# The copy of the transposed gate products out of PSUM, handed from VectorE to ScalarE in an expert stage

## The chip, the cores and the metric

The kernel runs on one core of a Trainium2 chip. The metric is the device time of one execution in microseconds; the median of a few executions counts. In the text a core's engines are TensorE (PE in the rows), VectorE (DVE), ScalarE (ACT), GpSimd (POOL) and SyncE (SP).

## The reference

Two stages follow each other on 4 × 512 tokens of 512 numbers. The first sends each token, by its id, through one of four small gated networks. The second, which is the one that the change touches, is a mixture of 32 experts with 8 experts for each token:

```
logits = x @ wg.T
scores = softmax(logits);  weights, idx = top_k(scores, 8);  weights /= sum(weights)
xs = x[t_s]                       # rows sorted by expert
g = ragged_dot(xs, w1, group_sizes)
u = ragged_dot(xs, v1, group_sizes)
h = silu(g) * u                   # 192 columns
ys = ragged_dot(h, w2, group_sizes)
out = zeros.at[t_s].add(ys * w_s[:, None])
```

The result is x plus tanh(gate) times this, after a layer norm.

## The kernel before

The 16,384 pairs of a token and an expert are sorted by expert and cut into tiles of 128 rows, each of one expert; 148 tiles are worked on. Products are taken in split precision: each operand is kept as a high and a low 16-bit part, and three products replace one.

One tile t of the expert stage goes through these steps:

1. GpSimd gathers its 128 rows (`gather_h`).
2. TensorE transposes them (`transpose_h`, L763, 8 transposes), and VectorE copies the result out of PSUM (`hT_out`, L1132, tile `xT`).
3. TensorE forms gate and value products (`up`, L657, 12 matmuls).
4. ScalarE takes silu of one half (L574, tile `sil`). VectorE multiplies by the other half and by the slot's gate (L1159, tile `hid`, called `th` in the rows since it shares that memory). ScalarE writes the high part (L579, `hhl`, called `guhl`), VectorE the low part (L1163, L1164).
5. TensorE transposes these gate products (`transpose_hid`, L784, 3 transposes) into bank 4 or 7, and the copy out of PSUM (`hidT_out`, L1148, tile `hidT`, called `guT`) makes them operands.
6. TensorE multiplies by w2 (`down`, L794 to L799, 5 matmuls). ScalarE copies the result out (`y_out`, L566, called `cstage`, and the list of rows `s_i`, L567), and GpSimd adds the rows to the output in memory (`add_rows`, L468).

The steps are software-pipelined. In step t, TensorE runs `up(t)`, `transpose_h(t+2)`, `down(t-2)`, `transpose_hid(t-1)`, in this order. So `down(t-1)`, in step t+1, waits for `hidT_out(t-1)` of step t (semaphore `s_hxe`, "hidT_ready"). `s_hx` ("hidT_done") says that the three transposes are finished.

Every engine runs a loop whose body is a group of four steps. At the head of a group each engine loads a word from on-chip memory that tells for four tiles which expert they belong to, and whether a tile has weights to split. The first tile of an expert has: while it is worked on, the next expert's weights, already in on-chip memory, are split into high and low parts in five pieces. ScalarE writes the high piece (`split_high`, L559), VectorE then the low one (`split_low`, L1125), which waits for the high one (`s_whi`, "weights_high"). TensorE waits for the low pieces only when it comes to the next expert.

Order on the engines is the order of the code. On VectorE a step is: L1159, `hT_out(t+2)`, L1163, L1164, `hidT_out(t-1)`, and, where there is a split, five low pieces. On ScalarE: L574, high piece 0, L579, high pieces 1 and 2, `y_out(t-2)`, high pieces 3 and 4.

Of the kernel before, what the change touches and what calls it, by code (L numbers as in the profile page):

```python
# [22 lines left out]
ACT = mybir.ActivationFunctionType  # L23
AX = mybir.AxisListType.X

P = 128
# [51 lines left out]
def at_least(eng, sem, value):  # L78

    if not (isinstance(value, int) and value <= 0):  # L80
        eng.wait_ge(sem, value)


def program(nc, x, itok, ctx4, g_x, g_f, wg, w1, v1, w2, out):
# [4 lines left out]
    with ExitStack() as ctx:  # L89
        def sb(name, shape, dt=F32):  # L90
            return ctx.enter_context(nc.sbuf_tensor(name, shape, dt))

        def sem(names):
            got = [ctx.enter_context(nc.semaphore(n)) for n in names.split()]
            return got if len(got) > 1 else got[0]
# [118 lines left out]
        t_words = sb("t_words", [1, 4, ML // 4], I32)  # L214
# [17 lines left out]
        hidT = guT[:, 0:6 * P].rearrange("p (t n) -> p t n", t=2)  # L232
# [10 lines left out]
        th_ = [tg, bank[7][:, :].bitcast(BF16)]  # L243
# [24 lines left out]
        s_sil, s_a, s_hh, s_hl, s_hx, s_hxe, s_md, s_y = sem("silu_done hid_done hid_high hid_low hidT_done hidT_ready md_done y_ready")  # L268
# [47 lines left out]
        def m_rounds(eng, step, words=None):  # L316
            def group(t):
                word = None if words is None else eng.value_load(words[0:1, dyn(t.n // 4 if t.i is None else t.i + t.c // 4, 1)],  # L318
                                                                 min_val=0, max_val=2 ** 30 - 1)
                for k in range(4):  # L320
                    step(t.plus(k), word, k)

            n = eng.value_load(m_groups[0:1, 0:1], min_val=0, max_val=(MT - M_PEEL) // 4)
            for t in range(0, M_PEEL, 4):
                group(At(None, t))
            with eng.Fori(0, n) as i:
                group(At(i, M_PEEL, 4))
            return At(n, M_PEEL, 4)

        def field(word, k):  # L330

            return (word >> (5 * k)) & 31
# [157 lines left out]
        def _(act):  # L490
# [64 lines left out]
            def split_high(e, n):  # L555

                act.wait_ge(s_win, e * 80 + 80)
                at = slice(n * WP, (n + 1) * WP)
                act.activation(wsp[:, dyn(e % SLOTS, 1), 0, at], wst[:, dyn(e % 2, 1), at], ACT.Copy).then_inc(s_whi, 1)  # L559

            def y_out(t):
                act.wait_ge(s_md, t.plus(1).n)

                if t.i is not None or t.n >= 4:
                    act.wait_ge(s_add[t.mod(4)], t.uses(4) * 16)
                act.activation(ysb[:, t.mod(4)], py[t.mod(2)][:, :], ACT.Copy).then_inc(s_y, 1)  # L566
                act.activation(s_i[:, t.mod(4):t.mod(4) + 1], m_row[:, dyn(t.n, 1)], ACT.Copy).then_inc(s_si, 1)  # L567

            def m_step(t, word, k):
                def part(t, split):  # L570

                    act.wait_ge(s_mu, t.plus(1).n)
                    at_least(act, s_a, t.n)
                    act.activation(sil[:, :], pu[t.mod(2)][:, 0:F], ACT.Silu).then_inc(s_sil, 1)  # L574
                    split(0)

                    act.wait_ge(s_a, t.plus(1).n)
                    at_least(act, s_hx, t.plus(-1).n)
                    act.activation(hhl[:, t.mod(2), 0:F], hid[:, t.mod(2)], ACT.Copy).then_inc(s_hh, 1)  # L579
                    split(1)  # L580
                    split(2)
                    if t.i is not None or t.n >= 2:
                        y_out(t.plus(-2))
                    split(3)
                    split(4)

                e = field(word, k)
                with act.If(e):
                    part(t, lambda n: split_high(e, n))
                with act.Else():  # L590
                    part(t, lambda n: None)
# [13 lines left out]
            slot_groups(act, ids, 0, SORT_GROUPS)  # L605
            act.wait_ge(s_eready, 1)
            end = m_rounds(act, m_step, t_words[:, 1])
            y_out(end.plus(-2))
            y_out(end.plus(-1))


# [210 lines left out]
        def _(dve):  # L822
# [299 lines left out]
            def split_low(e, n):  # L1122
                dve.wait_ge(s_whi, e * WPART + (n + 1))
                at = slice(n * WP, (n + 1) * WP)
                dve.tensor_tensor(wsp[:, dyn(e % SLOTS, 1), 1, at], wst[:, dyn(e % 2, 1), at], wsp[:, dyn(e % SLOTS, 1), 0, at],  # L1125
                                  ALU.subtract).then_inc(s_wlo, 1)

            def hT_out(t):
                b = t.mod(2)
                dve.wait_ge(s_htx, t.plus(1).n)  # L1130
                at_least(dve, s_mu, t.plus(-1).n)
                dve.tensor_copy(hT[:, b], tp[b]).then_inc(s_hte, 1)  # L1132

                dve.wait_ge(s_hrow[t.mod(4)], (t.uses(4) + 1) * 16)
                at_least(dve, s_a, t.plus(-1).n)
                at_least(dve, s_gw, t.n)
                dve.scalar_tensor_tensor(gw_all[:, :], iota_f[:, 0:E], t_exp[:, dyn(t.n, 1)],
                                         hrow_w[:, t.mod(4), D:ROW // 2].bitcast(F32), ALU.is_equal, ALU.mult,
                                         accum_out=gw[:, b:b + 1]).then_inc(s_gw, 1)

                r = t.mod(4)
                dve.tensor_copy(g_i[:, r:r + 1], m_row[:, dyn(t.plus(4).n, 1)]).then_inc(s_gi, 1)

            def hidT_out(t):
                b = t.mod(2)
                dve.wait_ge(s_hx, t.plus(1).n)
                at_least(dve, s_md, t.plus(-1).n)
                dve.tensor_copy(hidT[:, b], th_[b][:, 0:3 * P]).then_inc(s_hxe, 1)  # L1148

            def m_step(t, word, k):  # L1150
                def part(t, split):

                    b = t.mod(2)
                    n = t.plus(1).n

                    dve.wait_ge(s_gw, n)
                    dve.wait_ge(s_sil, n)
                    dve.wait_ge(s_mu, n)
                    dve.scalar_tensor_tensor(hid[:, b], sil[:, :], gw[:, b:b + 1], pu[b][:, F:GU], ALU.mult, ALU.mult).then_inc(s_a, 1)  # L1159
                    hT_out(t.plus(2))  # L1160

                    dve.wait_ge(s_hh, n)
                    dve.tensor_tensor(hhl[:, b, F:F + F2], hid[:, b, P:F], hhl[:, b, P:F], ALU.subtract)  # L1163
                    dve.tensor_tensor(hhl[:, b, F + F2:3 * P], hid[:, b, 0:P], hhl[:, b, 0:P], ALU.subtract).then_inc(s_hl, 1)  # L1164
                    if t.i is not None or t.n >= 1:
                        hidT_out(t.plus(-1))
                    for c in range(WPART):
                        split(c)

                e = field(word, k)  # L1170
                with dve.If(e):
                    part(t, lambda c: split_low(e, c))
                with dve.Else():
                    part(t, lambda c: None)
# [3 lines left out]
            dve.wait_ge(s_eready, 1)  # L1178
            hT_out(At(None, 0))
            hT_out(At(None, 1))  # L1180
            end = m_rounds(dve, m_step, t_words[:, 1])
            hidT_out(end.plus(-1))


_INS = ["x", "itok_BxS_13_99985", "ctx_2048", "g_xattn", "g_ffn", "L0_ffn_wg", "L0_ffn_w1", "L0_ffn_v1", "L0_ffn_w2"]
# [16 lines left out]
```

## Time and profile before

| | |
|---|---|
| median of 3 executions | 830.15 us (829.02 to 834.67) |
| the profiled execution | 829.35 us |
| its span, first to last instruction | 827.6 us |
| mean granted TensorE clock, as a share of 2.4 GHz | 0.95 |
| TensorE busy | 727.4 us (88%) |
| VectorE busy | 561.4 us (68%) |
| ScalarE busy | 418.0 us (51%) |
| GpSimd busy | 527.6 us (64%) |

The times are of whole executions; the span is what the rows cover, and the profiled execution has 1.75 us around it. Busy time is a share of the whole span and mixes the stages: the expert stage is the part from about 300 us to the end. A row of the timeline gives the start, the duration, the engine, the source line, the operation with output and input tiles, and how many instructions were merged; brackets give the engine's idle time just before it and who ended it.

### The profile page before, as it was taken

How to read it: one execution, taken by the hardware profiler on the slowest of the kernel's cores; microseconds unless marked ns; L12 is line 12 of the kernel's file. 1: busy time of each engine (PE TensorE's matmuls, PEld its weight loads, DVE VectorE, ACT ScalarE, POOL GpSimd, SP SyncE). 2: the span in 40 equal slices, each digit the busy share in tenths (PEclk: the TensorE clock that was granted, in tenths of full speed). 3: DMA queues.
4: the chain of work that ended last, by engine and by line, in shares of the span. 5: the costliest groups of instructions: out<-in, count | busy, mean ns of one | idle time of the engine just before them, and what ended most of it. 6: DMA issues, size and time to landing. Idle time of an engine off the chain costs nothing.

```text
span 827.6 us, 24613 instructions
## 1 busy us (share of the span) xinstructions
PE 727.4 (88%) x5313; PEld 460.8 (56%) x5407; DVE 561.4 (68%) x1909; ACT 418.0 (51%) x983; POOL 527.6 (64%) x454
## 2 busy tenths in 40 slices
PE   5699999953559889999999999999999999999991
PEld 4456566642436556566655666566666666666650
DVE  8568888888947457666766666656676676666650
ACT  3567777743634345445545544544454454445430
POOL 1568888870033576677666676777677666677762
PEclk9899999975769999999999999999999999999996
DMA  6713322320046798999899989999989998998873
GB/s 218 211 59 105 117 102 93 117 93 27 1 145 145 171 224 202 245 227 216 197 239 237 207 206 201 231 218 244 208 207 251 226 218 198 218 247 160 151 143 50
DMA packets 84705, 144.34 MB, mean 174 GB/s; under 512 B 8864, under 2 KB 41632, under 8 KB 84672
## 3 DMA queue, kind: packets, MB, share of 16 engines
q0 software_dynamic: 38272, 97.20, 53.7%
q1 hardware_dynamic: 46400, 46.76, 17.7%
q8 instruction: 13, 0.21, 0.1%
q14 instruction: 20, 0.16, 0.1%
HBM read 94.32 MB, written 49.61 MB: 174 GB/s over the span
## 4 chain that ended last, share of the span: by engine, by line
PE 52%; issue 5%; DMA 5%; ACT 2%; DVE 1%; DVEq 1%; ACTq 1%; POOL 0%; POOLq 0%
PE bank L657 28%; PE bank L763 6%; PE bank L795 4%; PE bank L799 3%; PE bank L798 3%; PE bank L796 3%; DMA out_rows<-cstage,s_i 3%; PE bank L784 2%; DMA xg<-table,g_i 2%; PE bank L794 2%; ACT wsp L559 2%; DVEq L318 1%; DVE guT L1148 0%; DVE wsp L1125 0%; ACTq L559 0%
## 5 line engine op out<-in xcount | busy, mean ns | idle before, releaser
L468 POOL DMA_INDIRECT out_rows<-cstage,s_i x148 | 240.9, 1627 | 136.5 <-ACT s_i L567 52.1
L657 PE MATMUL bank<-wsp,xT 128*128 x1776 | 315.2, 328 | 6.3 <-issue 6.2
L657 PEld LDWEIGHTS bank<-wsp,xT 128*128 128x128 f16 x1776 | 168.5, 98 | 104.6 <-issue 10.1
L455 POOL DMA_INDIRECT xg<-table,g_i x152 | 152.3, 1002 | 100.2 <-DVE g_i L1118 43.4
L1159 DVE SCALAR_TENSOR_TENSOR th<-sil,gw,bank 128x192 f32<-128x192 f32 x148 | 61.2, 413 | 187.8 <-ACT sil L574 181.1
L574 ACT ACTIVATE sil<-bank 128x192 f32<-128x192 f32 x148 | 48.4, 327 | 158.2 <-PE bank L657 152.1
L579 ACT ACTIVATE guhl<-th 128x192 bf16<-128x192 f32 x148 | 53.6, 362 | 109.9 <-DVE th L1159 109.9
L1132 DVE COPY xT<-bank 128x1024 f16<-128x1024 f16 x150 | 102.5, 684 | 9.2 <-PE bank L763 9.2
L566 ACT ACTIVATE cstage<-bank 128x512 f32<-128x512 f32 x148 | 87.2, 589 | 34.5 <-PE bank L799 34.3
L763 PE MATMUL bank<-id_h,xg 128*128 128x128 f16 x1200 | 93.2, 221 | 12.5 <-DMA xg<-table,g_i 12.5
L1125 DVE TENSOR_TENSOR wsp<-wst,wsp (+1 forms) x160 | 99.1, 685 | 0.1
L763 PEld LDWEIGHTS bank<-id_h,xg 128*128 128x128 f16 x1200 | 80.5, 99 | 33.2 <-DMA xg<-table,g_i 8.5
L559 ACT ACTIVATE wsp<-wst (+1 forms) x160 | 92.5, 618 | 0.9
L795 PE MATMUL bank<-wsp,guT 128*128 x148 | 56.3, 381 | 6.1 <-issue 1.3
L784 PEld LDWEIGHTS bank<-id_b,guhl 128*128 128x128 bf16 x444 | 37.3, 98 | 35.0 <-issue 0.3
L1148 DVE COPY guT<-bank 128x384 bf16<-128x384 bf16 x148 | 51.8, 350 | 7.0 <-PE bank L784 6.7
L796 PE MATMUL bank<-wsp,guT 128*128 x148 | 56.3, 381 | 0.0
L798 PE MATMUL bank<-wsp,guT 128*128 x148 | 56.3, 381 | 0.0
L799 PE MATMUL bank<-wsp,guT 128*128 x148 | 56.3, 381 | 0.0
L657 PE MATMUL bank<-CT,xT 128*128 x220 | 52.5, 386 | 3.8 <-ACT xT L527 3.4
L657 PE MATMUL bank<-CT,guT 128*128 x216 | 51.7, 379 | 2.3 <-ACT guT L519 1.7
L784 PE MATMUL bank<-id_b,guhl 128*128 128x128 bf16 x444 | 49.1, 220 | 0.0
(216 smaller groups left out, 992.5 us busy)
## 6 DMA issues: line engine op xcount, KB each, us to landing
wst<-in_L_ffn_w SPq DMA_DIRECT2D x32, 384.0 KB
wst<-in_L_ffn_v SPq DMA_DIRECT2D x32, 384.0 KB
wst<-in_L_ffn_w SPq DMA_DIRECT2D x32, 256.0 KB
wst<-in_L_ffn_w SPq DMA_DIRECT2D x64, 128.0 KB
cstage<-in_ctx SPq DMA_DIRECT2D x4, 1024.0 KB, 6.7
xg<-table,g_i POOLq DMA_INDIRECT x152
out_rows<-cstage,s_i POOLq DMA_INDIRECT x148
xg<-in_x,x_from POOLq DMA_INDIRECT x22, 3.8
```

What stands on the lines that cost most here:

```text
L455: pool.indirect_dma_start(hrow_w[:, r], None, table, bass.IndirectOffsetOnAxis(ap=g_i[:, r:r + 1], axis=0))\
L468: pool.indirect_dma_start(out, bass.IndirectOffsetOnAxis(ap=s_i[:, r:r + 1], axis=0), ysb[:, r], None, compute_op=ALU.add).then_inc(s_add[ ...
L559: act.activation(wsp[:, dyn(e % SLOTS, 1), 0, at], wst[:, dyn(e % 2, 1), at], ACT.Copy).then_inc(s_whi, 1)
L566: act.activation(ysb[:, t.mod(4)], py[t.mod(2)][:, :], ACT.Copy).then_inc(s_y, 1)
L657: mm_ = pe.matmul(dst, lhs[:, (part * KD + k) * P:(part * KD + k + 1) * P], weights(w, k), start=first and k == 0 and (part, w) == (0, 0), ...
L763: last = pe.transpose(tp[b][:, c * P:(c + 1) * P], hrow[:, t.mod(4), c * P:(c + 1) * P], id_h[:, :])
L784: last = pe.transpose(th_[b][:, c * P:(c + 1) * P], hhl[:, b, c * P:(c + 1) * P], id_b[:, :])
L795: pe.matmul(py[b][:, :], a, w2_(P, 1, 0), start=False, stop=False)
L796: pe.matmul(py[b][:, :], lo, w2_(P, 0, 0), start=False, stop=False)
L798: pe.matmul(py[b][:, :], c, w2_(P, 0, 1), start=False, stop=False)
L1125: dve.tensor_tensor(wsp[:, dyn(e % SLOTS, 1), 1, at], wst[:, dyn(e % 2, 1), at], wsp[:, dyn(e % SLOTS, 1), 0, at], ALU.subtract).then_inc( ...
L1132: dve.tensor_copy(hT[:, b], tp[b]).then_inc(s_hte, 1)
```

## The change

`hidT_out` is taken from VectorE's stream and put into ScalarE's, in every step, behind `y_out(t-2)` and ahead of high pieces 3 and 4. It is the same copy with the same waits and the same signal; the operation is ScalarE's activation Copy instead of VectorE's copy. The last one, behind the loop, stands on ScalarE between the last two `y_out`.

```diff
+            def hidT_out(t):
+                b = t.mod(2)
+                act.wait_ge(s_hx, t.plus(1).n)
+                at_least(act, s_md, t.plus(-1).n)
+                act.activation(hidT[:, b], th_[b][:, 0:3 * P], ACT.Copy).then_inc(s_hxe, 1)
...
                     if t.i is not None or t.n >= 2:
                         y_out(t.plus(-2))
+                    if t.i is not None or t.n >= 1:
+                        hidT_out(t.plus(-1))
                     split(3)
                     split(4)
...
             y_out(end.plus(-2))
+            hidT_out(end.plus(-1))
             y_out(end.plus(-1))
...
                     dve.tensor_tensor(hhl[:, b, F + F2:3 * P], hid[:, b, 0:P], hhl[:, b, 0:P], ALU.subtract).then_inc(s_hl, 1)
-                    if t.i is not None or t.n >= 1:
-                        hidT_out(t.plus(-1))
                     for c in range(WPART):
                         split(c)
```

On ScalarE, in the loop's fourth step and its branch with a split, this stood in a row before, from the wait for `down` on (`cstage` is the copy of `y_out`, `wsp` a high piece; ISA rows set registers or wait):

```order
L565 ISA [waits md_done]
L566 ACTIVATE cstage<-bank 128x512 [waits added1]
L567 ISA
L567 ACTIVATE s_i<-m_row 128x1
L559 ISA [waits weights_in]
L559 ACTIVATE wsp<-wst 128x512
```

and this stands there now:

```order
L565 ISA [waits md_done]
L566 ACTIVATE cstage<-bank 128x512 [waits added1]
L567 ISA
L567 ACTIVATE s_i<-m_row 128x1
L573 ACTIVATE guT<-bank 128x384 [waits md_done,hidT_done]
L559 ISA [waits weights_in]
L559 ACTIVATE wsp<-wst 128x512
```

The copy of 128 × 384 has come between the list of rows and high piece 3, with its two waits.

On VectorE, in the same branch, this stood from the low part of the gate products to the first low piece of the weights before:

```order
L1164 TENSOR_TENSOR guhl<-th,guhl 128x128
L1146 REGISTER_ALU
L81 REGISTER_ALU [waits hidT_done]
L1148 COPY guT<-bank 128x384 [waits md_done]
L1123 ISA
L1125 ISA [waits weights_high]
L1125 ISA
L1125 TENSOR_TENSOR wsp<-wst,wsp 128x512
```

and this stands there now:

```order
L1167 TENSOR_TENSOR guhl<-th,guhl 128x128
L1132 ISA
L1134 ISA [waits weights_high]
L1134 ISA
L1134 TENSOR_TENSOR wsp<-wst,wsp 128x512
```

The copy and the wait for the three transposes are gone from between them. TensorE's, GpSimd's and SyncE's instructions are as before.

## Rows read from the trace of the kernel before

**Rows 1.** Waits of 310 to 827 us: total us, times, longest us.

```profile
PE bank L794 <- DVE guT L1148: 8.2, 10, 1.2
...
PE bank L657 <- issue: 5.5, 9, 0.6
...
PE bank L795 <- issue: 1.1, 4, 0.3
```

**Rows 2.** Timeline of one step without a split, up to the next step's transposes.

```profile
505.89 0.61 PE L763 MATMUL bank<-id_h,xg 128*128 128x128 f16 x8
506.17 0.33 ACT L574 ACTIVATE sil<-bank 128x192 f32<-128x192 f32 x1 [1.43 <-PE bank L657]
506.33 0.38 PE L794 MATMUL bank<-wsp,guT 128*128 x1
...
507.41 0.33 PE L784 MATMUL bank<-id_b,guhl 128*128 128x128 bf16 x3
...
507.58 2.11 PE L657 MATMUL bank<-wsp,xT 128*128 x12
507.69 0.60 ACT L566 ACTIVATE cstage<-bank 128x512 f32<-128x512 f32 x1 [0.22 <-PE bank L799]
...
508.11 0.34 DVE L1148 COPY guT<-bank 128x384 bf16<-128x384 bf16 x1
508.19 0.19 ACT L567 ACTIVATE s_i<-m_row 128x1 int32 x1
...
509.53 0.61 PE L763 MATMUL bank<-id_h,xg 128*128 128x128 f16 x8
```

**Rows 3.** Timeline of ScalarE in the next step, with a split, and behind it.

```profile
512.54 0.19 ACT L567 ACTIVATE s_i<-m_row 128x1 int32 x1
512.63 1.14 ACT L559 ACTIVATE wsp<-wst  x2
...
516.30 0.19 ACT L567 ACTIVATE s_i<-m_row 128x1 int32 x1
```

**Rows 4.** Timeline of VectorE in the same stretch.

```profile
511.73 0.35 DVE L1148 COPY guT<-bank 128x384 bf16<-128x384 bf16 x1
512.02 3.10 DVE L1125 TENSOR_TENSOR wsp<-wst,wsp  x5
515.03 0.41 DVE L1159 SCALAR_TENSOR_TENSOR th<-sil,gw,bank 128x192 f32<-128x192 f32 x1
...
516.53 0.35 DVE L1148 COPY guT<-bank 128x384 bf16<-128x384 bf16 x1
```

**Rows 5.** Timeline around a split in the last step of a group.

```profile
493.50 1.14 ACT L559 ACTIVATE wsp<-wst  x2
...
496.80 0.41 DVE L1159 SCALAR_TENSOR_TENSOR th<-sil,gw,bank 128x192 f32<-128x192 f32 x1 [0.81 <-issue]
...
497.68 0.61 PE L763 MATMUL bank<-id_h,xg 128*128 128x128 f16 x8
...
498.30 0.35 DVE L1148 COPY guT<-bank 128x384 bf16<-128x384 bf16 x1
...
499.04 0.39 PE L794 MATMUL bank<-wsp,guT 128*128 x1 [0.75 <-DVE guT L1148]
...
502.24 0.61 PE L763 MATMUL bank<-id_h,xg 128*128 128x128 f16 x8
```

**Rows 6.** Timeline where a group of steps begins late on TensorE.

```profile
413.87 0.35 DVE L1148 COPY guT<-bank 128x384 bf16<-128x384 bf16 x1
...
416.62 2.12 PE L657 MATMUL bank<-wsp,xT 128*128 x12 [0.60 <-issue]
```

**Rows 7.** ScalarE's groups by form: count, busy us, mean ns, idle before.

```profile
L566 ACT ACTIVATE cstage<-bank 128x512 f32<-128x512 f32 x148 | 87.2, 589 | 34.5 <-PE bank L799 34.3
...
L519 ACT ACTIVATE guT<-bank 128x1024 bf16<-128x1024 bf16 x19 | 19.3, 1017 | 0.4 <-PE bank L700 0.4
```

**Rows 8.** Timeline of GpSimd at the end of the program.

```profile
813.06 1.55 POOL L468 DMA_INDIRECT out_rows<-cstage,s_i  x1 [4.13 <-DMA out_rows<-cstage,s_i]
```

More of the change, by code:

```diff
@@ L1142, in hT_out @@
                 dve.tensor_copy(g_i[:, r:r + 1], m_row[:, dyn(t.plus(4).n, 1)]).then_inc(s_gi, 1)
[L1144 to L1148, printed above, removed]
             def m_step(t, word, k):
@@ L1180, in _ @@
             hT_out(At(None, 1))
-            end = m_rounds(dve, m_step, t_words[:, 1])
-            hidT_out(end.plus(-1))
+            m_rounds(dve, m_step, t_words[:, 1])
 _INS = ["x", "itok_BxS_13_99985", "ctx_2048", "g_xattn", "g_ffn", "L0_ffn_wg", "L0_ffn_w1", "L0_ffn_v1", "L0_ffn_w2"]
```

## The prediction

> **What bounds the kernel now.** I read the waits of the expert stage first, then the timeline of single steps. In a step without a split [rows 2] TensorE is the engine without a gap: transposes at 505.89, `down` from 506.33, the three transposes of the gate products at 507.41, the next `up` at 507.58, the next transposes at 509.53, so 3.64 us a step. VectorE and ScalarE wait for it. So the 350 ns that leave VectorE, 148 times or 51.8 us, are worth nothing by themselves. What TensorE loses shows in the waits [rows 1]: `down` waits for the copy `hidT` ten times (two of them at the program's end), a new group's `up` starts 0.6 us late nine times, and four times `down` is late by under 0.3 us.
>
> Placing these on the timeline, all 21 inside the loop follow a split, and the kind is set by the place of the split in its group of four steps. Of 28 splits in the steady part, 8 fall on the last step of a group, 7 on the first, 9 on the second, 4 on the third. The last gives the long wait of `down`, the second the late `up`, the third the 0.3 us, the first nothing. A step with a long wait takes 502.24 − 497.68 = 4.56 us [rows 5], 0.92 over the 3.64; a late `up` costs 0.78 (3.71 against a deadline of 2.93, below), a short wait 1.1 / 4 = 0.27 [rows 1]. 8 × 0.92 + 9 × 0.78 + 4 × 0.27 = 15.5 us is all that the hand-over of `hidT` costs now. The question is whether ScalarE hands it over sooner or later, against two deadlines. I count from the start of a step's transposes (L763).
>
> - First deadline, for `down`: `hidT` ends at 498.30 + 0.35 = 498.65, and `down` follows at 499.04, 0.39 later [rows 5]. Undelayed, `down` starts at 3.64 + 0.44 of the next step, so `hidT` must be ready by 3.69.
> - Second deadline, where the step after next opens a group: `hidT` ends at 414.22, and the group's first `up` runs at 416.62, 2.40 later, though TensorE had idled only 0.60 us [rows 6]. TensorE's instruction stream, held at the wait for `hidT`, has `down`, three transposes, the jump back and the load of the word still to get through. The same 2.40 stands between the two in the other eight. Undelayed, that `up` starts at 1.69 + 3.64 = 5.33 [rows 2], so `hidT` must be ready by 2.93.
>
> **The price of the copy on ScalarE.** No row shows this copy of 384 columns. Silu of 192 columns out of PSUM takes 0.33 us [rows 2], the y copy of 512 takes 589 ns, and one of 1024 16-bit columns 1017 ns [rows 7]. From the last two, 0.836 ns a column, 384 come to 482 ns; I take 0.48. The bounds are the neighbours, 0.33 and 0.60. The instruction behind a y copy starts at 508.19, 0.10 before the copy ends [rows 2], so I let this one hold the engine for 0.38 us.
>
> The Trainium skill ("ScalarE: Activation LUTs", What ACT_TABLE_LOAD costs) gives 186 ns + 0.833 ns a column for an activation with immediate scale and bias, and 93 ns of overlap. For 512 columns that is 612 ns where the row has 589; for 384 an estimate of 506 ns, by which the sum below would be about 0.9 us larger. The row decides.
>
> **Steps without a split.** VectorE starts the copy at 2.22 and ends it at 2.56. ScalarE starts its y copy at 1.80 and the list of rows at 2.30 [rows 2]; what follows that starts 0.09 later [rows 3]. The transposes are finished at 1.85, so the new wait holds nothing up. The copy runs from 2.39 to 2.87: 0.31 later than now, yet 0.06 ahead of the second deadline and far ahead of the first. Silu of the next step is not due before 3.92. So it costs nothing, by a cover of 0.06 us at the 21 group starts (34 in the loop, less those 9 + 4 that come out late anyway).
>
> **The split step itself.** ScalarE reaches the list of rows at 512.54, 3.01 into the step [rows 3], so the copy runs from 3.10 to 3.58 instead of ending at 2.55 on VectorE [rows 4]. That is 0.11 ahead of the first deadline. It misses the second by 0.65 where the split is the third step of its group, 4 times; TensorE is then late enough to hide the 0.27 that those lose a step later. 4 × (0.65 − 0.27) = **+1.5 us**.
>
> **Behind the split.** High pieces 3 and 4 move 0.38 later and end at 4.62 instead of 4.24. VectorE's low pieces can begin at 2.20, where its copy stood, instead of 2.49 [rows 4]. Unhindered, the next product L1159 would run 0.29 earlier. But low piece 3 needs high piece 3, now finished at 3.48 + 0.62 = 4.10; with 0.15 for the signal it starts at 4.25, piece 4 at 4.85, and L1159 at 5.45 instead of 5.50. From L1159 to the end of `hidT` VectorE takes 516.88 − 515.03 = 1.85 [rows 4]; ScalarE takes 516.30 − 515.03 = 1.27 to the list of rows [rows 3, 4], + 0.09 + 0.48 = 1.84. `hidT` ends now at 516.88, 3.71 into its step (509.53 + 3.64 = 513.17), 0.78 past the second deadline; it comes 0.06 earlier, still 0.72 past it. 9 × 0.06 = **−0.5 us**. Where VectorE's gain goes is thus plain: it waits for ScalarE's last pieces.
>
> **A split in the last step of a group.** Here L1159 waits at VectorE's own jump back: it starts at 496.80, 0.81 idle, 2.16 after the last high piece ended at 493.50 + 1.14 [rows 5]. I take it as TensorE's 2.40 is taken: VectorE's stream is held at the wait for the last high piece, and reaches the next group a fixed time after that. Then L1159 moves with the high piece, 0.38 later, and so do `hidT` and `down`. 8 × 0.38 = **+3.0 us**.
>
> The Trainium skill ("Perfetto Trace Analysis", Sequencer-only Instruction) has an instruction of the sequencer wait for its semaphore inside the sequencer, while one for an engine is pushed on and waits in a queue. The wait for a high piece stands on a sequencer row of the order, which speaks for that reading and against the first rival; no row shows the sequencer itself.
>
> **The end of the program.** The copy of the last tile now stands behind a y copy, and `down` there comes some 0.5 us later. The last two additions of rows wait for their predecessors in memory, the first of them 4.13 us [rows 8], so this costs nothing.
>
> **Sum.** 1.5 − 0.5 + 3.0 = +4.0 us. From the profiled execution's 829.35 that is 833.4; it lies 0.8 under the median of the runs, against which it is 834.2. I say **834**. At 0.33 us for the copy (and 0.15 less of the engine) the last-step term falls by 8 × 0.30, the second by about 1.4, the third by 0.6: −0.4, so 829.8. At 0.60 each late hand-over grows: 8 × 0.24 + 9 × 0.24 + 4 × 0.12, and all 21 group starts lose 0.06: +9.8, so 840.
>
> **Rivals.**
> 1. VectorE's jump back is counted from its own last low piece (0.81 behind its end), not from the wait. Then the last-step term is 8 × −0.06 = −0.5 instead of +3.0, and the sum +0.5: **830.7**. For it: the rows fit both. Against it: TensorE's stream plainly runs ahead of its engine.
> 2. Slower: the cover of 0.06 at the ordinary group starts is gone, because the copy or its start on ScalarE is longer than I take it. Each 0.1 us costs 21 × 0.04 there and 0.1 × 38 behind splits (8 and 9 count double, 4 once); beyond 0.06 the total rises by 59 × the excess. From a copy of about 0.57 us on it is over 1%; at 0.60, **840**. For it: the margin is small, and the y copy is that long. Against it: two rows on either side give 0.48.
> 3. Faster: with 51.8 us off VectorE the hand-over behind splits meets both deadlines and all 15.5 us come back: **814.7**. It needs `hidT` 0.7 earlier there, where the rows give 0.06, and VectorE's free 0.29 would not do even without ScalarE's delay.
>
> **How the numbers follow.** Forecast 0.60, first rival 0.20, second 0.15, third 0.05. The range leaves out the third and the tail of the second: 828 to 840. Within 1% (8.3 us, about what a measurement of this kernel can tell from no change) lie the first rival and nearly all of the forecast, 0.78; slower by more are the second and the forecast's end, 0.17; faster by more the third, 0.05.
>
> **What the changed profile would show.** The copy on ScalarE at 0.48 us, starting 0.09 behind the list of rows. Groups of steps that begin late on TensorE 13 times (9 + 4) at 0.5 to 0.7 us idle; `down` waiting for ScalarE's copy 8 times in the loop, each about 0.4 longer than now; the four short waits gone; steps without a split still 3.64. VectorE's L1159 behind a last-step split at 6.8 into the step if the wait counts, at 6.35 if its own end does. I am wrong if ordinary steps grow, or if the copy behind a split ends before 3.5.

## The result, and the profile after

The changed kernel takes 836.17 us (median of 20 executions, 831.20 to 841.48) against 830.17 for the kernel before (20 executions). The ratio is 1.0075, with an interval of 1.006 to 1.009: about 6.2 us slower, 5.0 to 7.5. The span of the profiled execution is 833.2 us, 5.6 more than before.

The page's first part shows that the copies moved. VectorE went from 561.4 to 525.5 us of busy time, ScalarE from 418.0 to 474.3. TensorE's 733.5 cannot be set against the 727.4 before: both profiles have 5407 weight loads, but the one before has only 5313 matmul rows where this one has 5406, since some matmul records are missing from it.

```profile
PE 733.5 (88%) x5406; PEld 462.7 (56%) x5407; DVE 525.5 (63%) x1761; ACT 474.3 (57%) x1131; POOL 521.7 (63%) x454
```

The page's part on the costliest groups has the new copy (count, busy us, mean ns, idle before it). It takes 481 ns, where the prediction worked out 482 from [rows 7]:

```profile
L573 ACT ACTIVATE guT<-bank 128x384 bf16<-128x384 bf16 x148 | 71.1, 481 | 0.0
```

The waits of the expert stage, which answer to [rows 1] (total us, times, longest us):

```profile
PE bank L803 <- ACT guT L573: 11.3, 10, 1.5
...
PE bank L666 <- issue: 7.0, 9, 0.8
DVE wsp L1134 <- ACT wsp L559: 6.3, 24, 0.3
...
PE bank L666 <- DVE wsp L1134: 1.9, 4, 0.5
```

TensorE's first row is the wait of `down` for the copy, ten times as before but 3.1 us more in sum. The four short waits of `down` are gone, and in their place a group's `up` comes late four more times (the last row). The third row is new: VectorE's low pieces wait for ScalarE's high pieces.

The timeline of a step without a split, against [rows 2]:

```profile
420.25 0.61 PE L772 MATMUL bank<-id_h,xg 128*128 128x128 f16 x8
...
422.65 0.48 ACT L573 ACTIVATE guT<-bank 128x384 bf16<-128x384 bf16 x1
```

The copy runs from 2.40 to 2.88 into the step, 0.05 ahead of the second deadline of 2.93. These steps still take 3.64.

The timeline of a split on the second step of a group and of the step behind it, against [rows 3, 4, 6]. The split step starts at 408.38:

```profile
410.58 1.89 DVE L1134 TENSOR_TENSOR wsp<-wst,wsp  x3
...
411.48 0.48 ACT L573 ACTIVATE guT<-bank 128x384 bf16<-128x384 bf16 x1
...
411.85 1.14 ACT L559 ACTIVATE wsp<-wst  x2
...
412.02 0.61 PE L772 MATMUL bank<-id_h,xg 128*128 128x128 f16 x8
...
412.75 1.29 DVE L1134 TENSOR_TENSOR wsp<-wst,wsp  x2 [0.28 <-ACT wsp L559]
...
412.89 0.32 ACT L580 ACTIVATE sil<-bank 128x192 f32<-128x192 f32 x1
...
414.06 0.41 DVE L1162 SCALAR_TENSOR_TENSOR th<-sil,gw,bank 128x192 f32<-128x192 f32 x1
...
415.42 0.48 ACT L573 ACTIVATE guT<-bank 128x384 bf16<-128x384 bf16 x1
...
418.30 1.47 PE L666 MATMUL bank<-wsp,xT 128*128 x8 [0.78 <-issue]
```

In the split step itself the copy runs from 3.10 to 3.58, as predicted. VectorE begins its low pieces 2.20 into the step, then stands from 412.47, where high piece 3 ends (411.85 + 0.62), to 412.75. The product L1162 comes at 5.68 into the split step, where it was at 5.50 before; the copy ends at 415.90, 3.88 into its step, and the group's `up` follows 2.40 later.

The timeline of a split on the last step of a group, against [rows 5]:

```profile
496.44 1.14 ACT L559 ACTIVATE wsp<-wst  x2
...
496.61 0.61 PE L772 MATMUL bank<-id_h,xg 128*128 128x128 f16 x8
...
499.70 0.41 DVE L1162 SCALAR_TENSOR_TENSOR th<-sil,gw,bank 128x192 f32<-128x192 f32 x1 [1.07 <-issue]
...
500.28 0.61 PE L772 MATMUL bank<-id_h,xg 128*128 128x128 f16 x8
...
501.94 0.39 PE L803 MATMUL bank<-wsp,guT 128*128 x1 [1.06 <-ACT guT L573]
...
505.15 0.61 PE L772 MATMUL bank<-id_h,xg 128*128 128x128 f16 x8
```

The product follows the last high piece, which ends at 497.58, by 2.12. It is 6.73 into the split step, whose transposes were 3.64 ahead of 496.61. The step of 505.15 − 500.28 = 4.87 took 4.56 before.

The timeline of a split on the third step, which starts at 474.11:

```profile
477.21 0.48 ACT L573 ACTIVATE guT<-bank 128x384 bf16<-128x384 bf16 x1
...
480.08 2.12 PE L666 MATMUL bank<-wsp,xT 128*128 x12 [0.47 <-DVE wsp L1134]
```

The bracket names a low piece, since that was the last to be signalled. But the copy ends at 477.69, and `up` runs 2.39 later, as behind every late copy; so it is the copy that held the stream. This step takes 4.29, and the one behind it, 3.91 before, now takes 3.64.

### The profile page after: what moved, and what is told of

It is laid out like the page before. It is cut to its first block, busy times and chain, and to the rows that moved or that the text cites. A ratio compares the mean times of both kernels' runs of the same rounds, so it can differ in the third digit from the quotient of the medians.

```text
span 833.2 us, 24569 instructions
## 1 busy us (share of the span) xinstructions
PE 733.5 (88%) x5406; PEld 462.7 (56%) x5407; DVE 525.5 (63%) x1761; ACT 474.3 (57%) x1131; POOL 521.7 (63%) x454
## 4 chain that ended last, share of the span: by engine, by line
PE 55%; issue 5%; ACT 3%; DMA 3%; DVEq 1%; ACTq 1%; DVE 1%; POOL 0%; POOLq 0%
PE bank L666 29%; PE bank L772 6%; PE bank L803 3%; PE bank L808 3%; PE bank L805 3%; PE bank L807 3%; PE bank L804 3%; PE bank L793 2%; DMA xg<-table,g_i 2%; ACT wsp L559 2%; DMA out_rows<-cstage,s_i 1%; ACT guT L573 1%; DVEq L318 1%; DVE wsp L1134 0%; DVE th L1162 0%
## 5 line engine op out<-in xcount | busy, mean ns | idle before, releaser
L468 POOL DMA_INDIRECT out_rows<-cstage,s_i x148 | 235.3, 1590 | 146.8 <-ACT s_i L567 75.8
L1162 DVE SCALAR_TENSOR_TENSOR th<-sil,gw,bank 128x192 f32<-128x192 f32 x148 | 61.3, 414 | 225.5 <-ACT sil L580 216.3
L1134 DVE TENSOR_TENSOR wsp<-wst,wsp (+1 forms) x160 | 101.6, 687 | 7.6 <-ACT wsp L559 6.7
L573 ACT ACTIVATE guT<-bank 128x384 bf16<-128x384 bf16 x148 | 71.1, 481 | 0.0
L803 PE MATMUL bank<-wsp,guT 128*128 x148 | 56.5, 382 | 11.8 <-ACT guT L573 11.8
L805 PE MATMUL bank<-wsp,guT 128*128 x148 | 56.4, 381 | 0.0
L807 PE MATMUL bank<-wsp,guT 128*128 x148 | 56.4, 381 | 0.0
L808 PE MATMUL bank<-wsp,guT 128*128 x148 | 56.4, 381 | 0.0
L804 PE MATMUL bank<-wsp,guT 128*128 x148 | 56.4, 381 | 0.0
```

The lines of the kernel that those rows point to most:

```text
L468: pool.indirect_dma_start(out, bass.IndirectOffsetOnAxis(ap=s_i[:, r:r + 1], axis=0), ysb[:, r], None, compute_op=ALU.add).then_inc(s_add[ ...
L803: pe.matmul(py[b][:, :], a, w2_(P, 0, 0), start=True, stop=False)
L804: pe.matmul(py[b][:, :], a, w2_(P, 1, 0), start=False, stop=False)
L805: pe.matmul(py[b][:, :], lo, w2_(P, 0, 0), start=False, stop=False)
L807: pe.matmul(py[b][:, :], c, w2_(P, 0, 1), start=False, stop=False)
```

## The experiments

Theory: the copy itself and the two high pieces behind it each come later on ScalarE, and TensorE's deadlines behind splits are missed by so much more; VectorE's free time is worth nothing, as the last pieces hold it up. Rivals: the pieces alone are the loss (so the copy should go behind them), or the whole 15.5 us of stalls could be had by any place that is early enough. "Step" below is the time from one start of the eight transposes to the next. Each ratio is to the kernel before in runs on the same chip; the first four kernels shared one, the next four another. A ratio is not quite the quotient of the medians: for the first kernel below that would be 846.58 / 830.28 = 1.020.

**The copy behind the last pieces.**

```diff
                         y_out(t.plus(-2))
+                    split(3)
+                    split(4)
                     if t.i is not None or t.n >= 1:
                         hidT_out(t.plus(-1))
-                    split(3)
-                    split(4)
```

> The changed kernel with the copy behind high piece 4 instead of ahead of piece 3. Two-deadlines theory: in a split step the copy ends 1.04 us later, at 4.62 instead of 3.58, about 0.9 past the deadline of `down` (3.69), so each of 28 split steps is followed by a step 0.7 to 0.95 longer, and 1.69 longer where the split is the third step of its group; behind that nothing more is lost, though VectorE's next product L1162 runs about 0.45 earlier than in the changed kernel. Together 29 us where the changed kernel lost 21: about 843 us. Rival, that the time follows how late VectorE finishes its low pieces: it gets faster than the changed kernel, 826 to 830.

Measured: 846.58 us, ratio 1.0154 (1.0105 to 1.0204). Timeline of a split, here on the first step of a group:

```profile
516.92 0.61 PE L772 MATMUL bank<-id_h,xg 128*128 128x128 f16 x8
...
521.06 0.47 ACT L573 ACTIVATE guT<-bank 128x384 bf16<-128x384 bf16 x1
...
521.93 0.39 PE L803 MATMUL bank<-wsp,guT 128*128 x1 [0.76 <-ACT guT L573]
...
522.25 0.41 DVE L1162 SCALAR_TENSOR_TENSOR th<-sil,gw,bank 128x192 f32<-128x192 f32 x1
```

Without the copy ahead of the pieces VectorE's product L1162 comes at 5.33 into the step. But the copy now ends at 4.61 and misses the first deadline behind every split. The steps behind a split take 4.58 (split on the first of a group), 4.32 (second) and 4.70 (last), and the third itself loses 1.69. Against 3.64 that is 7 × 0.94 + 9 × 0.68 + 8 × 1.06 + 4 × 1.69 = 28 us where the changed kernel loses 8 × 1.23 + 9 × 0.95 + 4 × 0.65 = 21. The 7 us between them are what the two ratios give, (1.0154 − 1.0075) × 830 = 6.6. So the changed kernel's order of copy and pieces is the better of these two; the rival that puts the copy last falls.

**A second copy on ScalarE in steps without a split.** It takes the cover away. It writes an unused tile, and nothing is left out.

```diff
                         y_out(t.plus(-2))
+                    if extra:
+                        act.activation(sq[:, 0:340], ones[:, 0:340], ACT.Copy)
                     if t.i is not None or t.n >= 1:
                         hidT_out(t.plus(-1))
```

> The changed kernel with a further ScalarE copy of 340 columns to an unused tile (about 0.38 us) ahead of the copy, in steps without a split alone. Two-deadlines theory: an ordinary step has a cover of 0.05 us where the step after next opens a group and 0.8 elsewhere, so 21 group starts lose 0.33 each and the other ordinary steps nothing; behind splits 17 to 24 late steps lose 0.38 more. +13 to +16 us on the changed kernel: 849 to 852. Rival, that only steps behind splits are tight: +6.5 to +9, 842.5 to 845, with group starts in ordinary steps at 3.64.

Measured: 851.85 us, ratio 1.0235 (1.0191 to 1.0279). Timeline of a step and the next, which opens a group:

```profile
371.38 0.61 PE L774 MATMUL bank<-id_h,xg 128*128 128x128 f16 x8
...
374.15 0.48 ACT L573 ACTIVATE guT<-bank 128x384 bf16<-128x384 bf16 x1
...
375.02 0.61 PE L774 MATMUL bank<-id_h,xg 128*128 128x128 f16 x8
...
377.02 2.12 PE L668 MATMUL bank<-wsp,xT 128*128 x12
...
378.98 0.61 PE L774 MATMUL bank<-id_h,xg 128*128 128x128 f16 x8
```

Behind the added copy (L591, not shown, 0.48 us) the moved one ends at 3.25, 0.32 past the second deadline; the group's `up` comes 377.02 − 374.63 = 2.39 behind it, and the step takes 3.96, exactly 0.32 more. Other steps whose successor opens no group stay at 3.64, save the second ones behind a split, where ScalarE is still late: behind a split on the first step of a group, which cost nothing before, the copy ends 0.65 into that step and `down` is late by the first deadline (4.00, seven times). So the second deadline and the cover of 0.05 are real; where no split has delayed ScalarE they bind only where a group begins.

**The copy on ScalarE ahead of its high part of the products.**

```diff
                     split(0)
+                    if t.i is not None or t.n >= 1:
+                        hidT_out(t.plus(-1))
 
                     act.wait_ge(s_a, t.plus(1).n)
...
-                    if t.i is not None or t.n >= 1:
-                        hidT_out(t.plus(-1))
                     split(3)
```

> The changed kernel with the copy on ScalarE directly ahead of the high part of the gate products (behind high piece 0). Two-deadlines theory: the copy no longer stands behind L1162, L585, the y copy and the list of rows; it ends at about 2.43 in ordinary steps and 2.5 behind splits, under both deadlines, so the 21 us of stalls go: 815 us. Rival, that the late product turns up in another wait (the transposes of the gate products, or GpSimd behind later lists of rows): 824 to 830.

Measured: 835.81 us, ratio 1.0064 (1.0043 to 1.0085), no better than the change: a miss. Timeline of a split on the second step, which starts at 388.88, and of what follows:

```profile
390.86 0.49 ACT L573 ACTIVATE guT<-bank 128x384 bf16<-128x384 bf16 x1 [0.70 <-PE bank L793]
...
394.14 0.33 ACT L580 ACTIVATE sil<-bank 128x192 f32<-128x192 f32 x1
394.15 2.00 POOL L468 DMA_INDIRECT out_rows<-cstage,s_i  x1 [1.93 <-ACT s_i L567]
...
395.31 0.41 DVE L1162 SCALAR_TENSOR_TENSOR th<-sil,gw,bank 128x192 f32<-128x192 f32 x1
```

At its new place the copy must wait for the three transposes, and ScalarE stands 0.70 idle in a split step, with everything else queued behind: the next silu comes at 5.26 (4.51 in the split of the changed kernel above), the product at 6.43. So `hidT` was early, but what follows it was late. The waits show the same, and a second cost:

```profile
PE bank L666 <- DVE xT L1141: 5.7, 7, 1.1
...
PE bank L772 <- DMA xg<-table,g_i: 2.7, 5, 0.8
PE bank L803 <- ACT guT L573: 2.5, 2, 1.4
```

`down` has only the two waits at the program's end left. TensorE now waits for `xT`, VectorE's copy behind that product, and for gathered rows. A gather stands behind an addition of rows on GpSimd, and that waits 1.93 us here for its list of rows (1.47 at the same place in the kernel before), which ScalarE writes behind the y copy. That the late list is what delays the gathers is argued from this order, not isolated. In four of the nine groups behind a split on the second step `up` comes 1.79 behind the low part of the gate products, the wait that the next run brings out. Some 7 us are lost in steps with no split in the two ahead of them, where the kernel before loses nothing.

**The copy early on VectorE, in all steps.** From here on the kernel before is the base; the copy stays on VectorE.

```diff
                     dve.scalar_tensor_tensor(hid[:, b], sil[:, :], gw[:, b:b + 1], pu[b][:, F:GU], ALU.mult, ALU.mult).then_inc(s_a, 1)
+                    if t.i is not None or t.n >= 1:
+                        hidT_out(t.plus(-1))
                     hT_out(t.plus(2))
...
-                    if t.i is not None or t.n >= 1:
-                        hidT_out(t.plus(-1))
                     for c in range(WPART):
```

> The kernel before with VectorE's copy moved up, directly behind the product L1159 and ahead of `hT_out`. Two-deadlines theory: the copy ends at 2.3 in ordinary steps, about 2.5 behind splits and 3.45 behind a split in the last step of a group, where the deadline is 3.69; all 15.5 us of stalls go: 815 us. Rival, that engine work counts and not the place: VectorE has the same work as before, so 830; or a later `hT_out` makes `up` wait: 825.

Measured: 828.98 us, ratio 0.9975 (0.9953 to 0.9997): a miss as well. Timeline of a split on the second step:

```profile
391.62 0.36 DVE L1148 COPY guT<-bank 128x384 bf16<-128x384 bf16 x1 [0.86 <-PE bank L784]
...
396.07 0.41 DVE L1159 SCALAR_TENSOR_TENSOR th<-sil,gw,bank 128x192 f32<-128x192 f32 x1
...
396.39 0.35 DVE L1148 COPY guT<-bank 128x384 bf16<-128x384 bf16 x1
...
397.62 0.29 DVE L1166 TENSOR_TENSOR guhl<-th,guhl 128x128 bf16<-128x128 f32 x1
...
399.70 0.50 PE L657 MATMUL bank<-wsp,xT 128*128 x2 [0.92 <-issue]
```

In the split step VectorE stands 0.86 for the three transposes, so its low pieces and the product end that much later. The copy follows the product at once and ends at 396.74, by which `up` would come at 399.14. But the low part of the gate products (L1166) ends only at 397.91, and `up` comes 1.79 behind that. There is a third deadline, which I had not looked for: the three transposes wait in the same instruction stream for the low part, which must be ready by 5.33 − 1.79 = 3.54. Behind splits on the last step the stall is at most 0.16; on the second the step takes 4.73, longer than before, 9 × 1.1 = 9.9 us in all. Another 3.6 us are lost in steps that have no split in the two ahead of them; what holds TensorE there stays open.

**The pieces late, the copy left on VectorE.** A copy as long as the moved one, into an unused tile, in split steps alone.

```diff
                         y_out(t.plus(-2))
+                    if extra:
+                        act.activation(sq[:, 0:340], ones[:, 0:340], ACT.Copy)
                     split(3)
                     split(4)
```

> The kernel before, with a ScalarE copy of 340 columns to an unused tile (about 0.38 us) behind the y copy in split steps alone: high pieces 3 and 4 come as late as in the changed kernel, while `hidT` stays on VectorE. Theory, that VectorE's low piece 3 then waits 0.28 past the high piece and its product L1159 runs at about 5.7 instead of 5.5: the late group starts lose 0.18 more (9 times), a split in the last step 0.3 more (8 times), the third step's nothing new: +4 us, 834. Rival, the prediction's own reckoning with 0.15 for the signal, by which VectorE from 2.49 on is hardly held up: 8 × 0.38 alone, +3, and the late group starts unchanged at 4.42.

Measured: 834.18 us, ratio 1.0066 (1.0050 to 1.0081), so 5.5 us where the change lost 6.2, without moving the copy. Timeline of a split on the second step, which starts at 411.01:

```profile
413.50 3.18 DVE L1127 TENSOR_TENSOR wsp<-wst,wsp  x5
...
416.72 0.41 DVE L1161 SCALAR_TENSOR_TENSOR th<-sil,gw,bank 128x192 f32<-128x192 f32 x1
```

The low pieces begin 2.49 into the step, where they were before, and yet the product comes at 5.71, as in the changed kernel (5.68). So VectorE's freed 0.29 is indeed lost to ScalarE's last pieces. Steps behind a split take 0.22 more (second), 0.38 (last) and 0.05 (third), 9 × 0.22 + 8 × 0.38 + 4 × 0.05 = 5.2 us. The parts are not those of the change: there the late pieces cost 1.5 + 2.5 us by the steps, and the copy itself, late in a split on the third step, 1.5.

**The copy early on VectorE, only in steps without a split.** Split steps stay as they were, which avoids the 0.86 above. Three places: right behind the product; right behind the copy of `hT_out`; and behind the product with the low part next and `hT_out` last.

```diff
-                def part(t, split):
+                def part(t, split, early=False):
...
+                    if early and (t.i is not None or t.n >= 1):
+                        hidT_out(t.plus(-1))
                     hT_out(t.plus(2))
...
-                    if t.i is not None or t.n >= 1:
+                    if not early and (t.i is not None or t.n >= 1):
                         hidT_out(t.plus(-1))
...
-                    part(t, lambda c: None)
+                    part(t, lambda c: None, True)
```

> The kernel before; in steps without a split VectorE's copy stands directly behind the product L1159, in split steps where it stood. Theory with a third deadline (the low part of the gate products must be ready 1.79 us before a group's first `up`, as in the run with the copy early everywhere): `hidT` is ready at 2.5 behind splits, the low part at 3.7 where 3.54 is allowed; late group starts lose 0.2 instead of 0.78, the other stalls go: 816 to 818. Rival, that each microsecond taken from one wait turns up in the next: 826 to 830.

Measured: 816.25 us, ratio 0.9839 (0.9822 to 0.9856). Timeline behind a split on the second step:

```profile
395.52 0.28 DVE L1166 TENSOR_TENSOR guhl<-th,guhl 128x128 bf16<-128x128 f32 x1
...
395.74 0.61 PE L763 MATMUL bank<-id_h,xg 128*128 128x128 f16 x8
...
397.59 2.12 PE L657 MATMUL bank<-wsp,xT 128*128 x12
...
399.55 0.61 PE L763 MATMUL bank<-id_h,xg 128*128 128x128 f16 x8
```

The first two deadlines are met; `up` comes again 1.79 behind the low part (395.80), and the step takes 3.81, 0.17 over 3.64, which is the third deadline missed by that much. The second place:

```diff
                 dve.tensor_copy(hT[:, b], tp[b]).then_inc(s_hte, 1)
+                if then:
+                    then()
...
-                    hT_out(t.plus(2))
+                    hT_out(t.plus(2), (lambda: hidT_out(t.plus(-1))) if early and (t.i is not None or t.n >= 1) else None)
```

> As the run before, with the copy in steps without a split behind the copy of the transposed rows (L1132). Theory: `hidT` is ready at 3.14 behind splits (deadline 2.93), at 4.05 behind a split in the last step (3.68): 9 × 0.2 + 8 × 0.37 of the 15.5 us stay: 819 to 820. Rival: 826 to 830.

Measured: 818.64 us, ratio 0.9865 (0.9843 to 0.9886); steps behind a split take 3.86 (second) and 4.00 (last). The third place:

```diff
+                    if early and (t.i is not None or t.n >= 1):
+                        hidT_out(t.plus(-1))
+                    if not early:
+                        hT_out(t.plus(2))
...
                     dve.tensor_tensor(hhl[:, b, F + F2:3 * P], hid[:, b, 0:P], hhl[:, b, 0:P], ALU.subtract).then_inc(s_hl, 1)
+                    if early:
+                        hT_out(t.plus(2))
```

> The kernel before; in steps without a split VectorE does the copy, then the low part of the gate products, then the transposed rows. Theory: `hidT` at 2.5 and the low part at 3.3 behind splits meet all three deadlines; the transposed rows come 0.9 later, with 1.4 us to spare before `up`: 815 to 816, unless gathers, whose index is copied behind the rows, come late: then 820. Rival: 826 to 830.

Measured: **813.22 us**, ratio 0.9813 (0.9795 to 0.9831), the best kernel here; 0.0187 × 829.41 = 15.5 us, all that the hand-over cost. From the loop's fifteenth step on, the steps are 1.1 us over 3.64 each in sum, where the kernel before has 16.0. The waits of TensorE's matmuls from 310 us on, all that are listed, both at the program's end:

```profile
PE bank L794 <- ACT cstage L566: 1.0, 1, 1.0
PE bank L794 <- DVE guT L1148: 0.9, 1, 0.9
```

Timeline behind a split on the second step:

```profile
390.90 0.61 PE L763 MATMUL bank<-id_h,xg 128*128 128x128 f16 x8
...
393.10 0.35 DVE L1148 COPY guT<-bank 128x384 bf16<-128x384 bf16 x1
...
393.83 0.28 DVE L1167 TENSOR_TENSOR guhl<-th,guhl 128x128 bf16<-128x128 f32 x1
...
394.54 0.61 PE L763 MATMUL bank<-id_h,xg 128*128 128x128 f16 x8
...
396.24 2.11 PE L657 MATMUL bank<-wsp,xT 128*128 x12
```

The copy ends 2.55 into its step and the low part at 3.21, ahead of 2.93 and 3.54, so the group's `up` starts 1.70 behind the transposes, as in any other step.

**The copy on ScalarE ahead of the y copy.** The base is the changed kernel again.

```diff
                     split(2)
-                    if t.i is not None or t.n >= 2:
-                        y_out(t.plus(-2))
                     if t.i is not None or t.n >= 1:
                         hidT_out(t.plus(-1))
+                    if t.i is not None or t.n >= 2:
+                        y_out(t.plus(-2))
                     split(3)
```

> The changed kernel with the copy ahead of the y copy instead of behind the list of rows. Theory: behind splits the copy ends 0.57 us earlier, at 3.32 (deadline 2.93) and 4.37 behind a split in the last step (3.68), and at 3.01 in the split step; 9 × 0.39 + 8 × 0.69 + 4 × 0.1 = 9.4 us of stalls where the kernel before has 15.5 and the changed one 21: 824. The list of rows comes about 0.5 later in ordinary steps. Rival, that later lists hold GpSimd up and its gathers TensorE, as they may have done with the copy further ahead on ScalarE (list 0.9 later): 830 or more.

Measured: 824.15 us, ratio 0.9909 (0.9883 to 0.9935). The wait of `down` for the copy, which was 11.3 us in sum:

```profile
PE bank L803 <- ACT guT L573: 4.8, 8, 1.4
```

Steps behind a split take 4.01 to 4.19 (second), 4.14 to 4.34 (last) and 3.71 (third). So ScalarE can do this copy with a gain, at a place ahead of its 0.60 us y copy; that the y copy and the list of rows come later by one such copy costs less than this gives.

## Why the prediction was near, and where it missed

The time lies inside the range, 2 us above the 834 forecast, with the sign of the forecast's sum. Term by term:

| term | predicted | measured, from the steps |
|---|---|---|
| steps without a split | 0 | 0 (3.64) |
| split on the third step | 4 × (0.65 − 0.27) = +1.5 | 4 × (0.65 − 0.27) = +1.5 |
| split on the second step | 9 × −0.06 = −0.5 | 9 × +0.17 = +1.5 |
| split on the last step | 8 × +0.38 = +3.0 | 8 × +0.31 = +2.5 |
| sum | +4.0 | +5.5 (span +5.6) |

That the sum of the steps meets the span so closely is in part chance. Ahead of the loop, where nothing was changed, the changed kernel's profile is 1.0 us longer, and its first fourteen steps, which come before the 28 splits counted here, are 0.9 shorter together; the two cancel. The steps behind them add up to 16.0 us over 3.64 each before and 21.6 now, which is the 5.6.

- **The price of the copy** held: 481 ns, by two rows on either side. The Trainium skill ("ScalarE: Activation LUTs", What ACT_TABLE_LOAD costs) has a formula from which an estimate of 506 ns follows, 25 more than this trace shows; the measurement decides.
- **Steps without a split** held, by 0.05 us of cover, and the second run shows what they cost without it. The second rival's mechanism is real, but its condition, a copy of 0.57 us or more, did not come about.
- **The term of the split on the second step** was mis-sized, with the wrong sign. The mechanism given, that VectorE is held up by ScalarE's last high pieces, was borne out; how long it takes from there to the product was not. Set against the prediction's chain, two sizes were off. The signal from ScalarE to the waiting low piece took 0.28 us, where I had set 0.15; and the product starts 0.02 behind the end of the last low piece, where it started 0.09 ahead of it before [rows 4]. Together that is the 0.23 between 5.45 and the 5.68 measured. The runs allow a simpler reading: in a split on any of the first three steps the product starts 1.05 to 1.10 behind the end of high piece 4 in every run where that piece holds VectorE up (this one, the two with an added copy, the copy behind the pieces and the copy ahead of the y copy), whether VectorE's last low piece ends 0.06 behind the product's start or 0.06 ahead of it. So the product seems to be timed from the wait for the high piece here too, as at a group's end, and not from VectorE's own pieces. In the kernel before it is 1.26 or more behind. The rest of the chain, 1.84 from the product to the end of the copy and 2.40 from there to `up`, came out as predicted. The run with late pieces alone shows the same product at 5.71 with the copy still on VectorE, so the pieces alone suffice for this loss.
- **A split on the last step** held in mechanism. The first rival, the jump back counted from VectorE's own last low piece, would put the product at 6.35; it came at 6.73, 2.12 behind the high piece, and this rival falls. In the run with the copy behind the pieces the product is 2.10 to 2.14 behind the high piece too, while its distance from VectorE's last low piece varies from 0.74 to 1.00. The Trainium skill ("Perfetto Trace Analysis", Sequencer-only Instruction) shows such a wait in the sequencer and not in the engine, and the trace is in line with it: the product comes 2.16 behind the end of the high piece before, 2.12 now. The term came out 0.5 smaller, since `hidT` moved by 0.31 to 0.33 instead of 0.38. Of the 0.31, 0.02 lies in the step right behind the split (3.66).
- **The end of the program** held: from the last transposes to the end of the span it takes 23.5 us before and now.
- **The third rival** fell for this change, for the reason given: `hidT` had to come 0.7 earlier. The run with the low part first does that and gains the 15.5 us.

Two of my expectations failed behind the prediction, in the runs with the copy earliest on either engine. Both looked at the deadlines of `hidT` alone. A copy that is early in the stream stands there until TensorE's transposes are done, 0.70 or 0.86 in a split step, and the delay goes to all that is queued behind it. Left open is how much of the ScalarE run's loss is from the gathers.

## What to carry to other kernels

Work that is taken off an engine with slack is worth what the place in the two streams makes it worth: here the same copy gave ratios from 0.981 to 1.015, and the best kept it on the engine where it was. Before moving an instruction, write down every deadline of the consumer's stream, with the waits that hold it at a loop's end, and what is queued behind the new place. Where a wait that was covered becomes a real one, price it by a row of such a wait, not by an unhindered row.

## What the hardware showed that I had not expected

- A wait at the end of a group reaches the next group's first instruction a fixed time later, which differs with what stands between: 2.40 us on TensorE from the copy `hidT` to `up`, 1.79 from the low part to `up`, 2.10 to 2.22 on VectorE from the high piece to the product.
- From the end of the copy to `down` it takes 0.39 to 0.40 us where `down` is in the second step of a group. In the run with the copy behind the pieces it was 0.14 in a third or fourth step and 0.52 in a first one, so the first deadline, 3.69, is not one number for all steps. In the changed kernel the copy of a split on the last step of a group, whose `down` is in a first step, ends at 3.58 and misses it by 0.02: that step takes 3.66.
- VectorE's pieces overlap (five in 3.10 us before, and the last two in 1.29 now, of about 0.69 each). Where they wait for ScalarE, 0.28 us pass from the end of the high piece to the low one, and the product behind them starts 0.02 behind the last piece instead of 0.09 ahead of its end.
